# Statistics finished by groups of four batches, and a weight's scale from two bit operations

## What was changed

Mean and deviation are finished for five groups, batches 0-1, 2-3, 4-7, 8-11 and 12-15, instead of eight pairs. From batch 2 on, `moments` runs six batches ahead instead of four; the first two batches of the loop take two batches of statistics each. The scale is made with an exclusive or and a mask on the bound's bits and then a minimum and an addition, instead of shift, negate-and-add, clip and shift. `scale_from` no longer leaves the exponent in `exps`, so that `tile_scales` and `out_scales` extract it again by a shift.

```diff
@@ -261,6 +261,14 @@
 
         SUMS = (1, 2, 3, 4, 6, 7, 8, 9, 10, 11, 12, 14)
         HIGHS = (3, 4, 5, 6, 7, 8, 9, 11, 12, 13, 14, 15)
+
+        GROUPS = [(0, 2), (2, 4)] + [(g, g + 4) for g in range(4, B, 4)]
+
+        def group_of(b):
+            return [i for i, (b0, b1) in enumerate(GROUPS) if b0 <= b < b1][0]
+
+        def group_at(b):
+            return {max(b0 - 2, 0): i for i, (b0, _) in enumerate(GROUPS) if i > 0}.get(b)
 
         def xn_free(eng, i):
 
@@ -549,12 +557,12 @@
             act.dma_start(thr_bc[:, :], threshold.partition_broadcast(P)).then_inc(s["p_late"], 16)
 
             def deviation(i):
-                cols = slice(2 * i * Q, (2 * i + 2) * Q)
+                cols = slice(GROUPS[i][0] * Q, GROUPS[i][1] * Q)
                 act.wait_ge(s["ve_ok"], i + 1)
                 a.activation(rstd[:, cols], ve[:, cols], ACT.Sqrt).then_inc(s["std"], 1)
 
             def normal(b):
-                act.wait_ge(s["rstd_ok"], b // 2 + 1)
+                act.wait_ge(s["rstd_ok"], group_of(b) + 1)
                 for q in range(Q):
                     t = b * Q + q
                     last = a.activation(xn_(b)[:, q * D:(q + 1) * D], xu_(b)[:, q * D:(q + 1) * D], ACT.Identity,
@@ -595,8 +603,8 @@
             a.activation(lam[0:N, 1:2], lam[0:N, 0:1], ACT.Exp, scale=-1.0).then_inc(s["lam_exp"], 1)
             for b in range(B):
 
-                if b % 2 == 0 and b // 2 + 1 < PAIRS:
-                    deviation(b // 2 + 1)
+                if group_at(b) is not None:
+                    deviation(group_at(b))
                 if b + 1 < B:
                     turned(b + 1)
                 if b + 2 < B:
@@ -999,7 +1007,7 @@
 
             def variance(i):
 
-                c0, c1 = 2 * i * Q, (2 * i + 2) * Q
+                c0, c1 = GROUPS[i][0] * Q, GROUPS[i][1] * Q
                 for c in range(c0, c1):
                     last = v.bn_aggr(mv[:, 2 * c:2 * c + 2], stats[:, c * 6:(c + 1) * 6])
                 link(last)
@@ -1032,11 +1040,13 @@
             def scale_from(n, count, sums):
                 m, ex = wmax[:, n:n + count], exps[:, n:n + count]
                 link(v.tensor_reduce(m, sums.rearrange("p (n c) -> p n c", c=P), AX.X, ALU.max))
-                link(v.tensor_scalar(ex, m.bitcast(I32), 23, None, ALU.logical_shift_right))
-                link(v.tensor_scalar(ex, ex, -1.0, 268.0, ALU.mult, ALU.add))
-                link(v.tensor_scalar(ex, ex, 250.0, 4.0, ALU.min, ALU.max))
-                v.tensor_scalar(scale_w[:, n:n + count].bitcast(I32), ex, 23, None,
-                                ALU.logical_shift_left).then_inc(s["wscale_ok"], 1)
+                link(v.tensor_scalar(ex, m.bitcast(I32), 0x7FFFFFFF, 0x7F800000, ALU.bitwise_xor, ALU.bitwise_and))
+                v.tensor_scalar(scale_w[:, n:n + count].bitcast(I32), ex, float(237 << 23), float(13 << 23),
+                                ALU.min, ALU.add).then_inc(s["wscale_ok"], 1)
+
+            def exponents(n, count):
+                link(v.tensor_scalar(exps[:, n:n + count], scale_w[:, n:n + count].bitcast(I32), 23, None,
+                                     ALU.logical_shift_right))
 
             def weight_scales(n):
                 dve.wait_ge(s["bound_ok"], n + 1)
@@ -1131,13 +1141,14 @@
             for b in range(B):
                 if b > 1:
                     add_y(b - 2)
-                if b % 2 == 0 and b // 2 + 1 < PAIRS:
-                    rstd_of(b // 2 + 1)
-                if b + 4 < B:
-                    last = moments(b + 4)
-                    if b % 2 == 1:
+                if group_at(b) is not None:
+                    rstd_of(group_at(b))
+                ahead = b + 6 if b > 1 else 4 + 2 * b
+                if ahead < B:
+                    last = moments(ahead)
+                    if b > 1 and ahead + 1 == GROUPS[group_of(ahead)][1]:
                         link(last)
-                        variance((b + 3) // 2)
+                        variance(group_of(ahead))
                 if b == 13:
                     link(v.memset(cnt[:, 0:1], 0.0))
                     v.tensor_scalar(order, iota_f[:, 0:E], -1.0, float(E), ALU.mult, ALU.add)
@@ -1150,8 +1161,11 @@
                     low_part(HIGHS.index(b - 1), raw_at(HIGHS.index(b - 1)))
                 if b == 0:
                     setup()
+                    moments(5)
                 if b == 1:
                     w_norms()
+                    link(moments(7))
+                    variance(2)
                 if b == 8:
                     dve.wait_ge(s["bmax_in"], 16)
                     v.tensor_reduce(bmax[:, E:2 * E], b1_all.rearrange("a (p e) -> a e p", e=E), AX.X, ALU.max).then_inc(s["bmax_used"], 1)
@@ -1318,6 +1332,7 @@
 
             def tile_scales():
 
+                exponents(0, E)
                 ex_in = exps[:, 0:E]
                 link(v.tensor_scalar(tmp_i[:, 0:E], ex_in, -1.0, 254.0 - 11.0, ALU.mult, ALU.add))
                 link(v.tensor_scalar(tmp_i[:, 0:E], tmp_i[:, 0:E], 1.0, None, ALU.max))
@@ -1331,6 +1346,7 @@
 
             def out_scales(e0, e1, scaled):
                 dve.wait_ge(s["wscale_ok"], scaled)
+                exponents(E + e0, e1 - e0)
                 t_ = tmp_i[:, e0:e1]
                 link(v.scalar_tensor_tensor(out=t_, in0=exps[:, E + e0:E + e1], scalar=-1.0, in1=exp_h[:, e0:e1],
                                             op0=ALU.mult, op1=ALU.subtract))
```

## The computation

```python
# u: (16, 512, 256); N = 64 states; E = 8 experts, F = 1024
xn  = (u - mean(u)) / sqrt(var(u) + 1e-5)              # per token, over 256
Bu  = xn @ B_w.T                                       # (16, 512, 64)
h[t] = sigmoid(log_lambda) * h[t-1] + Bu[t]            # written as an FFT convolution
ssm = h @ C_w.T + D * xn
aff = (xn @ waff.T) / (|xn| * |waff| + 1e-9)           # router, per token and expert
cap = clip(floor(512 * sigmoid(mean(aff) - threshold)), 4, 512)
mask[e] = (argmax(aff) == e) & (rank of the token for expert e in its batch < cap)
ffn = sum over e of gelu((xn * mask[e]) @ W1[e] + b1[e]) @ W2[e] + b2[e]
out = u + ssm + ffn
```

## Where the time went without the edit

| what | value |
|---|---|
| time, median of 3 runs | 632.66 us (630.95 to 634.14) |
| span of the profiled execution | 632.1 us |
| granted TensorE clock, mean of the span | 0.957 of full speed |
| TensorE matmul busy | 580.8 us, 92% |
| VectorE busy | 431.0 us, 68% |
| ScalarE busy | 432.6 us, 68% |
| GpSimd busy | 460.8 us, 73% |

### Its profile

The page is one execution under the profiler, slowest core; times in us unless marked ns, Lnnn a source line. Parts: engine busy times, 40 slices in busy tenths (PEclk is TensorE's granted clock), DMA queues, the critical chain, the costliest instruction groups (busy, mean ns, idle before and its releaser), DMA issues.

```text
span 632.1 us, 16452 instructions
## 1 busy us (share of the span) xinstructions
PE 580.8 (92%) x4597; PEld 492.8 (78%) x4598; DVE 431.0 (68%) x831; ACT 432.6 (68%) x783; POOL 460.8 (73%) x618
## 2 busy tenths in 40 slices
PE   2987868989889999999999999999999999999992
PEld 1555545657678998989898898989898898989882
DVE  5789998987988989885655555645555555646554
ACT  4877677845978977886766767575766667575750
POOL 1999887971055434888878788888888888888855
PEclk9979778879799999999999999999999999999997
DMA  8993865736321314512222212122212212111110
GB/s 310 412 391 138 267 221 182 239 157 228 111 91 40 101 35 121 182 53 69 70 80 77 77 54 58 52 72 73 68 45 59 75 45 66 57 58 34 52 45 31
DMA packets 33588, 72.63 MB, mean 115 GB/s; under 512 B 6520, under 2 KB 19089, under 8 KB 33553
## 3 DMA queue, kind: packets, MB, share of 16 engines
q1 hardware_dynamic: 21488, 46.67, 20.9%
q0 software_dynamic: 11232, 25.20, 13.1%
q10 hardware_dynamic: 832, 0.31, 0.2%
HBM read 50.64 MB, written 27.00 MB: 123 GB/s over the span
## 4 chain that ended last, share of the span: by engine, by line
PE 75%; DVE 10%; issue 6%; ACT 5%; DMA 2%; POOL 1%; DVEq 0%; ACTq 0%; SPq 0%; POOLq 0%
PE ps_bu L919 10%; PE ps_bu L920 10%; PE ps_bu L921 10%; PE ps_t L890 5%; PE ps_t L892 5%; PE ps_t L891 5%; PE ps_y L892 5%; PE ps_y L890 5%; PE ps_y L891 5%; PE ps_bu L744 3%; ACT area L560 2%; PE ps_t L726 2%; PE ps_y L758 2%; PE ps_num L872 1%; PE ps_t L801 1%
## 5 line engine op out<-in xcount | busy, mean ns | idle before, releaser
L1364 DVE SCALAR_TENSOR_TENSOR ring<-ring,h_scale 128x512 f16<-128x512 f32 x156 | 115.9, 751 | 138.3 <-ACT ring L686 137.5
L919 PE MATMUL ps_bu<-area,ring 128*128 x616 | 167.9, 273 | 0.3 <-issue 0.3
L920 PE MATMUL ps_bu<-area,ring 128*128 x616 | 167.9, 273 | 0.0
L921 PE MATMUL ps_bu<-area,ring 128*128 x616 | 167.9, 273 | 0.0
L686 ACT ACTIVATE ring<-ring,h_act 128x512 f16<-128x512 f32 x144 | 104.0, 722 | 27.1 <-ACT ring L678 27.1
L494 POOL DMA_INDIRECT out<-ring,idx_b x74 | 94.7, 1280 | 17.3 <-issue 12.4
L456 POOL DMA_INDIRECT work<-xn_rows,idx_x x70 | 86.9, 1241 | 24.8 <-issue 24.2
L678 ACT ACTIVATE ring<-ps_t,b1t,inv_in 128x256 f32<-128x256 f32 x156 | 78.6, 556 | 33.2 <-PE ps_t L892 27.9
L504 POOL DMA_INDIRECT work<-base_rows,idx_b x74 | 79.2, 1070 | 17.1 <-issue 15.7
L890 PE MATMUL ps_t<-work,area 128*128 128x256 f16 x312 | 85.1, 273 | 1.7 <-ACT work L588 1.7
L892 PE MATMUL ps_t<-work,area 128*128 128x256 f16 x312 | 85.0, 273 | 0.0
(11 more groups left out here) (289 smaller groups left out, 1074.3 us busy)
## 6 DMA issues: line engine op xcount, KB each, us to landing
ring<-L_ffn_W SPq DMA_DIRECT2D x14, 1024.0 KB, 6.4
xn_rows<-area SPq DMA_DIRECT2D x8, 1024.0 KB, 8.6
base_rows<-area SPq DMA_DIRECT2D x8, 1024.0 KB, 7.2
area<-L_attn_u SPq DMA_DIRECT2D x7, 1024.0 KB, 19.1
work<-L_ffn_W SPq DMA_DIRECT2D x3, 1024.0 KB, 5.8
area<-L_ffn_W SPq DMA_DIRECT2D x3, 1024.0 KB, 5.4
work<-base_rows,idx_b POOLq DMA_INDIRECT x74, 2.8
out<-ring,idx_b POOLq DMA_INDIRECT x74
```

Source lines behind the costliest of these rows:

```text
L919: t.matmul(dst, hh, wh, start=(c == 0), stop=False)
L920: t.matmul(dst, hh, wl, start=False, stop=False)
L921: last = t.matmul(dst, hl, wh, start=False, stop=(c == C - 1))
L1364: v.scalar_tensor_tensor(out=hlo[p][:, cs], in0=h32[:, cs], scalar=h_scale[:, bass.ds(e, 1)], in1=hhi[p][:, cs], op0=ALU.mult, op1=ALU.sub ...
```

## A guess before measuring

No engine alone bounds the first stage, VectorE comes nearest. Blocks 6.8 plus scale 2.3 minus burst 2.5 give 6.6 us off, of which 5 us is kept: 627.5 us, range 621.5 to 633.0 us.

## Timing with the edit

The edit saved 1.1% of the run time.

| | time, median | ratio to before, 95% interval |
|---|---|---|
| before | 633.40 us (630.95 to 634.74) | |
| changed | 627.03 us (625.11 to 627.52) | 0.9894 (0.987 to 0.9918) |
| changed, compared a second time | 627.16 us (625.71 to 629.90), before 632.84 us | 0.9928 (0.9906 to 0.995) |

A forecast was written before the change was run, and what follows sets the result against it.

The forecast's parts named there:

- VectorE comes nearest to setting the pace of the stage: First stage: no engine alone sets the pace; VectorE comes nearest, busy 16.92 and 18.51 of 20 us, TensorE 17.68 and 16.23.
- GpSimd, which was also named as holding something back: First stage: GpSimd, busy 19.31 of 20 us from 40 us on, would with TensorE's chain hold back some gain.
- Three finishing blocks: VectorE's blocks ahead of batches 6, 10 and 14 disappear, 2.3 us each, counted in full as 6.8 us gained.
- The scale's operations: Two operations fewer in each of twelve weights, about 0.19 us each: 4.5 us of VectorE, half on the path, 2.3 us.
- The burst ahead of batch 4: Extra statistics, 3.3 us, and aggregations, 1.2 us, come before batch 4; some fill waits, so 2.5 us is charged.
- The groups of four as such: First group must be complete before batch 4, charged 2.5 us; batches 6, 10, 14 find their deviation ready, ScalarE doesn't wait.
- 1.6 held back for TensorE and GpSimd: First stage: GpSimd and TensorE's own chain hold back some of the 6.6 us sum; 5 us is kept.
- The losing case that the prediction named: Burst delays batch 4 by the full 4.5 us, GpSimd and TensorE set the pace, no VectorE time comes back: about 636 us.

## Looking back

### Why the prediction was right, and which of its terms were off

The cause of the gain is the work that left VectorE's list in the loop over the batches: when it was put back into the changed kernel, as three unused blocks of the same operations and as the scale in four operations, the kernel took 632.65 us, against 632.84 us for the kernel before and 627.16 us for the changed one on the same chip. The forecast of 627.5 us, from 5 us of gain, met the measured 627.03 us (633.40 us before). Its terms did not all hold.

- VectorE comes nearest to setting the pace of the stage, with TensorE close behind: this held, though the busy shares it was read from don't show it (in the stretch from 40 to 60 us GpSimd's 19.31 and TensorE's 17.68 us were above VectorE's 16.92 us). VectorE's list became 10.5 us shorter up to the last scan, and the scan came 5.0 us earlier; VectorE's waits for TensorE rose from 6.4 to 13.7 us. GpSimd, which was also named as holding something back, does not show among VectorE's waits in this stage; it shows in the length of the blocks, 2.3 us beside GpSimd's work and 1.0 us without.
- Three finishing blocks, 6.8 us, all on the path: this is the step that failed, by its size. The blocks are about as long as read, 2.0 to 2.4 us, but with three unused ones put in, the time rose by 3.0 us (from 627.1 us, the mean of the changed kernel's two medians, to 630.06 us), and by 2.0 us with the scale in four operations (630.64 to 632.65 us). One block had been seen on the chain of waits and three were counted in full. In fact all three were on the chain of the kernel before; here are the last operations of the second and third (start, length, what):

```profile
83.13 0.66 DVE work L1018
...
117.06 0.66 DVE work L1018
```

Being on the chain says what the operation cost then, not what comes next on it once it is gone. In the changed kernel the chain in the first block's place runs through TensorE's transposes and products, from 42.55 to 51.46 us, and VectorE waits 1.50 us for the bound there. In the third's place the scan of batch 12, which had followed the block, now waits for TensorE's product (VectorE's timeline):

```profile
113.31 1.22 DVE L1032 TENSOR_TENSOR_SCAN work<-lam,ps_bu 72x512 f32<-72x512 f32 x1 [0.77 <-PE ps_bu L752]
```

- The scale's operations, 4.5 us of which half were counted, 2.3 us: right within what the runs resolve. With two of the four left out alone, the kernel before gained 2.05 us (0.4 to 3.2 us by the interval), for two operations of 154 ns less, at 0.19 us from start to start, in each of twelve scales; the four put back into the changed kernel cost 3.5 us, and 2.6 us with the blocks in. The Trainium skill, in "VectorE: DVE Perf Modes", section "Rules for kernel authors", advises for chained operations of this engine to reduce their number rather than the semaphores between them. These runs agree as to the number; none of them left out the semaphores alone. Whether the operations cost by VectorE's time or because ScalarE gets its scale later isn't shown: between 16 and 146 us ScalarE waited 16.5 us for scales in the kernel before and 13.4 us in the changed one.
- The burst ahead of batch 4, charged with 2.5 us: the scan of batch 2 is 2.2 us later, and 2.8 us more of statistics in the burst made the kernel 2.2 us slower, with the scan of batch 14 still 3.0 us later. The charge was about right, and it lasts.
- The groups of four as such were taken for a pure cost, the burst. With the blocks and the scale's operations put back, the regrouped kernel stands at 632.65 us against 632.84 us, so that something worth about 2 us, with as much uncertainty, offsets the burst. ScalarE's normalisation of batch 6 no longer waits 2.89 us, three of the eight variance steps fall away, and the products described below met a higher clock in the trace; which of them it is, no run told apart.

So the 5.7 us from 632.84 to 627.1 us divide into 2.5 us for the blocks, 3.1 us for the scale (the means of the two differences given for each, 3.0 and 2.0, 3.5 and 2.6 us) and 0.2 us for the rest, rounded; as all are differences of the same few times, that they add up proves nothing. The forecast came to 5 us by 6.8 + 2.3 - 2.5 less 1.6 held back for TensorE and GpSimd. The blocks were counted 4.3 us too high, of which the 1.6 us held back are a part; the scale came out 0.8 us higher than counted, and the benefit that offsets the burst was left out. These errors nearly cancelled, so that the closeness of the total is in part luck. The losing case that the prediction named, the burst's full 4.5 us lost and nothing regained, adds up to 637.2 us from 632.66 us and not to the 636 us it gave. Each of these differences is uncertain by some 2 us, as the intervals of single runs are about 0.2% either way; the 6.8 us lie outside even so.

One more piece of the two traces is not the change's doing for certain. TensorE runs a block of 32 matrix products with a weight matrix ahead of the last routing transposes. In the kernel before they took 9.11 us and ended 2.1 us after the last scan, and the next step had to wait for them (timelines of TensorE: start, length, engine, line, operation):

```profile
140.14 9.11 PE L801 MATMUL ps_t<-ring,gelu_b 128*128 128x256 f32 x32
149.18 0.64 PE L750 MATMUL ps_num<-ident,work 8*128 8x8 f32 x4
```

In the changed kernel they took 7.07 us and were done before the scan:

```profile
134.03 7.07 PE L809 MATMUL ps_t<-ring,gelu_b 128*128 128x256 f32 x32
142.23 0.64 PE L758 MATMUL ps_num<-ident,work 8*128 8x8 f32 x4 [1.13 <-DVE work L1032]
```

The stretches of the trace before (from:to in us, length, busy us of TensorE, its weight load, VectorE, ScalarE and GpSimd, each with its count, then granted clock, DMA share, GB/s) show half speed, the 1.2 GHz level, from 136 to 144 us, although TensorE was busy throughout.

```profile
136.00:140.00 4.00, 4.00 (x10) 1.48 (x9) 3.77 (x7) 0.00 (x0) 2.48 (x4) 0.50 0.00 0
140.00:144.00 4.00, 4.00 (x12) 3.19 (x12) 3.41 (x6) 2.45 (x2) 0.00 (x0) 0.50 0.00 0
```

In the changed kernel a stretch with the lower clock ended just before the products (0.57 from 130 to 134 us), and from 134 to 142 us the clock was at full speed, 2.4 GHz:

```profile
134.00:138.00 4.00, 4.00 (x21) 3.54 (x20) 3.86 (x6) 1.43 (x1) 1.55 (x2) 1.00 0.00 0
138.00:142.00 4.00, 3.10 (x15) 2.38 (x13) 3.97 (x3) 2.06 (x3) 0.00 (x0) 1.00 0.80 248
```

So up to 2.0 us of the 6.3 us between the two profiled spans arise here; 1.1 us of it is left at the first row gather. The products took 7.07 us in the profiled execution of every kernel that was run but the one before, also with only the groups changed (630.64 us) and with only the scale changed (630.79 us), whose medians gain about as much, and of the kernel with all the work put back (631.74 us, at a median of 632.65 us no faster than before). How often the kernel before meets the lower clock there stays open, and with it how much of each difference to its median this is. The main comparison, 627.16 against 632.65 us, has 7.07 us on both sides. But the mean clock of the whole span differs there too: 0.961 on average in the seven runs of the changed kernel and 0.953 in the ten with the work put back (0.955 in the sixteen of the kernel before beside them). In the few runs at like clocks a smaller difference is left: four runs of the changed kernel at 0.957 to 0.959 took 626.99 to 629.90 us, two of the other at 0.957 and 0.960 took 632.03 and 630.59 us. The mean clock alone doesn't tell the time either: the kernel before took 632.91 to 633.12 us at 0.951 and 633.58 to 634.94 us at 0.957 on another chip. Whether the clock follows from VectorE's work, and how much of the 5.5 us it is, no run separates.

### What to carry to other kernels

An operation on the chain of waits is worth its length only until the next engine's chain takes over: of 10.5 us that VectorE no longer spent, 7.3 us came back as its waits for TensorE. Before counting several like pieces in full, look at how much slack the second engine has where each of them sits. To learn whether an engine's time or a hand-over matters, put the removed operations back with nothing that reads them: here three such blocks cost 2.0 to 3.0 us, so that the engine's time counts. The whole gain was undone only with the scale's operations put back too, and those are read.

### What the runs showed of the hardware

A small operation of VectorE with two tensor inputs costs about 0.17 us in these traces with GpSimd idle, and up to some 0.7 us while GpSimd is at work. VectorE's timeline of the changed kernel, a finishing block at batch 10:

```profile
99.31 0.25 DVE L1022 RECIPROCAL rstd<-rstd 128x16 f32<-128x16 f32 x1 [0.58 <-ACT rstd L562]
99.60 0.68 DVE L1023 SCALAR_TENSOR_TENSOR work<-rstd 128x16 f32<-128x16 f32 x1
100.32 0.17 DVE L1024 TENSOR_TENSOR work<-work 128x16 f32<-128x16 f32 x1
100.53 0.18 DVE L1025 SCALAR_TENSOR_TENSOR rstd<-work,rstd 128x16 f32<-128x16 f32 x1
100.73 0.18 DVE L1026 SCALAR_TENSOR_TENSOR work<-work,rstd 128x16 f32<-128x16 f32 x1
```

and GpSimd's timeline of the same stretch:

```profile
95.53 4.71 POOL L417 TENSOR_TENSOR area<-area,work 128x256 f32<-128x256 f32 x4
103.10 2.47 POOL L413 TENSOR_TENSOR work<-area,d_bc 128x256 f32<-128x256 f32 x1 [2.85 <-ACT area L568]
```

GpSimd stops at 95.53 + 4.71 = 100.24 us. The operation with two inputs that began before that took 0.68 us and ended at 100.28 us, 0.04 us behind GpSimd's; the three after it, of the same size, took 0.17 to 0.18 us. So its length reads as a wait for GpSimd's operation to end, and not as slower work. The first removed block in the kernel before shows the same: two of its operations end at 47.87 and 48.68 us, where operations of GpSimd end at 47.84 and 48.66 us, and the one between them, which began in the gap, took 0.17 us. The Trainium skill, in "GPSIMD Engine Reference", section "Specifications", says that GpSimd shares its SBUF interfaces with VectorE and contends with instructions that have two SBUF inputs; this trace agrees. A block of five operations, a reciprocal and four of this kind, took 2.3 us beside GpSimd, and 1.0 us at 102.35 us of the kernel before, where GpSimd was idle.
